# A GpSimd subtraction made by an accumulating DMA, and two more tiles split into high and low parts

## The chip, the cores and the metric

One core of one Trainium2 chip. The metric is the device time of one execution in microseconds; the time before is the median of three runs.

## The reference

A compressed interaction network of three layers over 512 samples with 32 fields and embedding dimension 16. Cut to what is computed:

```python
x = x0                                             # [512, 32, 16]
for (W, b), split in zip(params, (True, True, False)):
    z = einsum('bhd,bmd->bhmd', x, x0).reshape(B, h * 32, D)
    xk = relu(einsum('oc,bcd->bod', W, z) + b[None, :, None])    # 128 rows
    if split: x, xk = xk[:, :64], xk[:, 64:]
    else:     x = xk
    results.append(xk)
y = sum(concatenate(results, axis=1), axis=2) @ Wo.T + bo        # [512, 1]
```

## The kernel before

The 512 samples times 16 dimensions are 8192 columns, done in 16 chunks of 512. The products z of a layer are rows; 128 of them by 512 columns are a tile, and four tiles are a group. Per chunk layer 1 has one group (it uses the symmetry of x with itself, hence a fifth, quarter tile of squares), layers 2 and 3 have four each. In iteration i the kernel does layer 1 of chunk i, layer 2 of chunk i-1 and layer 3 of chunk i-2, in this order: nine groups, called positions 0 (layer 1), 1 to 4 (layer 2) and 5 to 8 (layer 3). All five engines run their own program over the same sequence of groups and meet at semaphores; every program is in order, and groups have running numbers q.

A tile is multiplied with its weights in one of two ways. A native tile is a plain fp32 matmul (L990). A split tile is taken apart: the high part zh is the product rounded to fp32r, the low part zl the rest, and three fp32r matmuls add high x weights-high (L979), high x weights-low (L981) and low x weights-high (L999). `SPLIT` says how many tiles of each group are split (the last ones of the four), `BY_DVE` whether the last of these is made by VectorE: that tile's product goes to PSUM (`zx_ps`, in a bank by `ZX_BANK`), ScalarE rounds it and VectorE itself subtracts (L812); its matmuls are L985 and L1003. The parts zh and zl have room for three tiles in a ring slot (`PARTS`); where a group needs a fourth, `FOURTH` gives it one of two buffers apart.

The life of a group: VectorE multiplies (L713) into z, ScalarE rounds to zh (L561), GpSimd subtracts zl = z - zh (L664) for the tiles that are not VectorE's, TensorE does the high matmuls, then the native ones, then the low ones, and signals `front_used` after the native and `group_used` after the low ones. z, zh and zl are rings of `RING` = 3 slots, so the group that is written takes the slot of q - 3. The waits that keep this order are, ahead of VectorE's product and ahead of GpSimd's subtraction:

```python
dve.wait_ge(zl_ready, splits_before(q - RING + 1))
dve.wait_ge(front_used, splits_before(q - RING + 1))
...
pool.wait_ge(group_used, q - (RING - 1))
pool.wait_ge(zh_ready, splits_before(q) + 1)
```

Between these ScalarE copies the factors to PSUM (L470, L464), applies bias and relu (L508, L519); VectorE sums results over the embedding dimension (L675). SyncE loads, per iteration: the spread of layer 1's result over partitions (a_rep, L401, two of 256 KB), the next fields (shifted, L376 and L378), the spread of layer 2's result, and the next chunk's second factors (b_fac, L391, 2048 KB), which wait until all products of the iteration are made. GpSimd issues no DMA. The first groups (`NATIVE`) are all native; the middle iterations are a loop on every engine, the first four and the last ones are written out.

Of the kernel before, what the change touches and what calls it, by code (L numbers as in the profile page):

```python
# [38 lines left out]
F32 = mybir.dt.float32  # L39
# [19 lines left out]

SPLIT = {1: (2,), 2: (3, 3, 3, 3), 3: (3, 4, 3, 4)}
BY_DVE = {1: (1,), 2: (1, 0, 1, 0), 3: (1, 1, 1, 1)}
DRAIN_SPLIT, DRAIN_BY_DVE = (3, 3, 3, 3), (1, 0, 1, 0)
ZX_BANK = {0: 0, 1: 1, 3: 0, 5: 0, 6: 1, 7: 0, 8: 1}
FOURTH = {6: 0, 8: 1}
X_TILE = {2: 3, 3: 3}
POOL_TILE = {1: (2,), 2: (1, 1, 1, 1), 3: (1, 0, 1, 0)}
QUARTER = {1: 1, 2: 0, 3: 0}
ROWS = 2 * Q  # L70
PARTS = 3
ZT = 4
# [92 lines left out]
def splits_before(q):  # L165

    return q - natives_before(q)


def natives_before(q):  # L170

    return sum(n < q for n in NATIVE) if isinstance(q, int) else len(NATIVE)


def i_is(i, number):
# [36 lines left out]
def slot_of(i, k):  # L212

    return (groups_before(i) + k) % RING if isinstance(i, int) else k % RING
# [15 lines left out]
def cin_kernel(nc, xt, xb, x0, pick, rep, w1, w2, w3, cols, bo, out):  # L230
    with ExitStack() as ctx:
# [3 lines left out]
        def sem(name):  # L235
            return ctx.enter_context(nc.semaphore(name))
# [93 lines left out]
        z_ready = sem("z_ready")  # L330
        zh_ready = sem("zh_ready")
        zl_ready = sem("zl_ready")
        zx_ready = sem("zx_ready")
        zxh_ready = sem("zxh_ready")
        zxl_ready = sem("zxl_ready")
# [124 lines left out]
        def _(act):  # L460
# [91 lines left out]
            def body(i):  # L552
                here = {step[0]: (step, k) for k, step in enumerate(steps(i))}
                for pos in positions(i):
                    if pos in here and not is_native(here[pos][0][3]):
                        (pos, layer, g, q, e), k = here[pos]
                        slot, (native, end, by_dve) = slot_of(i, k), parts_of(i, layer, g)


                        act.wait_ge(z_ready, q + 1)  # L560
                        nc.scalar.activation(zh[:, slot, 0:end - native, :], z[:, slot, native:end, :], ACT.Copy  # L561
                                             ).then_inc(zh_ready, 1)
                        if layer == 1:
                            squares(i, slot, end - native)
                        elif by_dve:
                            act.wait_ge(zx_ready, products_before(i, k) + 1)
                            nc.scalar.activation(dve_part("high", pos, slot, end - native), zx_ps[:, ZX_BANK[pos], :], ACT.Copy  # L567
                                                 ).then_inc(zxh_ready, 1)

                    if i_is(i, 0):
                        if pos == 0:
                            first_results()
                            round_w(2, 0)
                            a_to_psum(2, 1, 0)
                            round_w(2, 1)
                        continue
                    if i_is(i, 1):  # L580
                        if pos == 3:
                            round_w(3, 0)
                        if pos == 4:
                            act.wait_ge(b0_made, 2 * GT)
                            x_to_psum(1)
                            round_w(3, 1)
                        if pos == 0:
                            x_to_sbuf(2, 0)
                        continue
                    if i_is(i, 2):  # L590
                        if pos == 5:
                            x_to_sbuf(1, 1)
                            a_to_psum(3, 1, 0)
                        if pos == 6:
                            results_to_sbuf(2, 0)
                            results_to_sbuf(1, 1)
                        if pos == 7:

                            act.wait_ge(z_ready, groups_before(2) + 2)
                            x_to_psum(2)  # L600
                            a_to_psum(2, 0, 1)
                        if pos == 0:
                            a_to_psum(2, 1, 1)
                        if pos == 2:
                            y_to_sbuf(1, 2)
                        if pos == 4:
                            x_to_psum(3)
                            a_to_psum(2, 0, 2)
                        continue
                    if pos == 0 and i_is(i, NCHUNK):  # L610
                        act.wait_ge(z_ready, groups_before(i))
                        act.wait_ge(zx_ready, products_before(i))
                    if pos == 0 and exists(i - 1):
                        a_to_psum(2, 1, i - 1)
                    if pos == 1 and i_is(i, 3):
                        y_to_sbuf(2, 1)
                    if pos == 3 and exists(i - 2):
                        a_to_psum(3, 0, i - 2)
                    if pos == 5 and exists(i - 2):
                        a_to_psum(3, 1, i - 2)  # L620
                    if pos == (6 if i_is(i, NCHUNK + 1) else 3) and exists(i - 3):
                        y_to_sbuf(3, i - 3)
                    if pos == 4 and exists(i):
                        y_to_sbuf(1, i)
                    if pos == 5 and exists(i + 1):
                        x_to_psum(i + 1)
                    if pos == 7 and exists(i):
                        a_to_psum(2, 0, i)
                    if pos == (6 if i_is(i, NCHUNK) else 8 if i_is(i, 3) else 7) and exists(i - 1):
                        y_to_sbuf(2, i - 1)  # L630
# [7 lines left out]
        @block.gpsimd  # L638
        def _(pool):
            nc.gpsimd.memset(ones[:], 1.0).then_inc(ones_set, 1)  # L640
            nc.gpsimd.memset(pooled3[:], 0.0).then_inc(zeros_set, 1)

            def split_w(layer, part):

                pool.wait_ge(w_rounded[layer], part + 1)
                tiles = split_part(layer, part)
                nc.gpsimd.tensor_tensor(wl[layer][:, tiles, :], w_raw[layer][:, nat[layer]:, :][:, tiles, :],
                                        wh[layer][:, tiles, :].bitcast(F32), ALU.subtract).then_inc(w_split[layer], 1)

            split_w(2, 0)  # L650
            split_w(2, 1)

            def body(i):
                for k, (pos, layer, g, q, e) in enumerate(steps(i)):
                    if i_is(i, 1) and pos == 4:
                        split_w(3, 0)
                        split_w(3, 1)
                    if is_native(q):
                        continue
                    slot, (native, end, by_dve) = slot_of(i, k), parts_of(i, layer, g)  # L660
                    if not isinstance(q, int) or q >= RING:
                        pool.wait_ge(group_used, q - (RING - 1))
                    pool.wait_ge(zh_ready, splits_before(q) + 1)
                    nc.gpsimd.tensor_tensor(zl[:, slot, 0:end - native, :], z[:, slot, native:end, :],  # L664
                                            zh[:, slot, 0:end - native, :].bitcast(F32), ALU.subtract
                                            ).then_inc(zl_ready, 1)

            iterate(pool, body, NCHUNK + 1)

        @block.vector  # L670
        def _(dve):
# [53 lines left out]
            def product(i, step, k, held):  # L725
# [30 lines left out]
                if is_native(q - RING):  # L756
                    dve.wait_ge(group_used, q - (RING - 1))
                elif not isinstance(q, int) or q >= RING:

                    dve.wait_ge(zl_ready, splits_before(q - RING + 1))  # L760
                    dve.wait_ge(front_used, splits_before(q - RING + 1))

                if is_native(q):
# [20 lines left out]
                if layer > 1:  # L784
                    multiply(z[:, slot, 0:end, :], factor, others[:, 0:end, :]).then_inc(z_ready, 1)
                else:
                    pool = POOL_TILE[layer][g]
                    multiply(z[:, slot, native:end, :], factor, others[:, pool:pool + end - native, :]
                             ).then_inc(z_ready, 1)
                if by_dve and layer > 1:  # L790
                    done = e - held
# [83 lines left out]
        def _(pe):  # L875
# [54 lines left out]
            def body(i):  # L930
                for k, (pos, layer, g, q, e) in enumerate(steps(i)):
# [38 lines left out]


                    by_pool = end - native
                    pool = POOL_TILE[layer][g] if by_dve else native
                    places = [(t, splits.index((g, pool + t))) for t in range(by_pool)]
                    x_part = end - native
                    x_weights = splits.index((g, X_TILE[layer])) if by_dve and layer > 1 else None
# [16 lines left out]
                    if i_is(i, 1) and layer == 1:  # L993
                        first_rows(2, slice(0, CH), (x_ready[2], 1)).then_inc(a_in_psum[3][0], 1)
                    last = g == GROUPS[layer] - 1
                    pe.wait_ge(zl_ready, splits_before(q) + 1)
                    for t, w in places:
                        end_here = last and not by_dve and t == by_pool - 1
                        mm = nc.tensor.matmul(y, wh[layer][:, w, :], zl[:, slot, t, :], start=False, stop=end_here)  # L999
# [71 lines left out]
```

## Time and profile before

| | us |
|---|---|
| median of 3 runs (lowest, highest) | 451.32 (449.9, 453.33) |
| the profiled execution | 449.82 |
| its span in the trace | 448.0 |
| TensorE busy | 438.9 |
| VectorE busy | 421.0 |
| GpSimd busy | 404.6 |
| ScalarE busy | 330.2 |

The span goes from the first instruction of the program to the last. A busy engine is one that executes an instruction; TensorE's matmuls are pipelined, so its busy time is read with the starts of its matmuls. PE is TensorE, PEld its weight loads, DVE VectorE, ACT ScalarE, POOL GpSimd, SP SyncE.

### The profile page before, as it was taken

The page shows a single profiled execution, that of the slowest core. Times are in us where ns is not written, and L with a number is a line of the kernel's source. Part 1 is how long each engine was busy: PE and PEld are TensorE (multiplying, and loading weights), DVE is VectorE, ACT ScalarE, POOL GpSimd, SP SyncE. Part 2 cuts the span into 40 slices and gives each one's busy share as a digit, 9 for nine tenths or more (in the row PEclk, how much of TensorE's full clock was granted, in tenths as well). Part 3 has the DMA queues.
Part 4 walks back from the last instruction along what each step waited for, and adds up shares of the span by engine and source line. Part 5 has one row for each costly group of instructions (what it writes and reads, how often), then busy time and mean ns, then how long its engine had stood idle before and what let it go on. Part 6 is the DMA issues. An engine that isn't in the chain of part 4 may idle for free.

```text
span 448.0 us, 5968 instructions
## 1 busy us (share of the span) xinstructions
PE 438.9 (98%) x1648; PEld 306.0 (68%) x1648; DVE 421.0 (94%) x405; ACT 330.2 (74%) x433; POOL 404.6 (90%) x148
## 2 busy tenths in 40 slices
PE   7897999999999999999999999999999999999998
PEld 3544677767777677777767777777777777776774
DVE  3759989999999999999999999999999999999997
ACT  4526788869688795968869687886968788685662
POOL 0354999999999999999999999999999999998995
PEclk9999999999999999999999999999999999999999
DMA  8919758576737275583727557273765824331100
GB/s 306 314 30 263 288 165 256 151 227 165 236 91 230 86 206 183 160 238 72 228 99 194 203 158 239 58 220 121 183 214 136 251 47 124 124 57 39 29 20 0
DMA packets 17441, 71.80 MB, mean 160 GB/s; under 512 B 2067, under 2 KB 2323, under 8 KB 13332
## 3 DMA queue, kind: packets, MB, share of 16 engines
q1 hardware_dynamic: 17140, 70.99, 53.8%
q10 hardware_dynamic: 288, 0.66, 0.5%
q8 instruction: 6, 0.10, 0.1%
q14 instruction: 7, 0.06, 0.0%
HBM read 55.38 MB, written 0.00 MB: 124 GB/s over the span
## 4 chain that ended last, share of the span: by engine, by line
PE 86%; DVE 6%; issue 2%; ACT 2%; POOL 2%; DMA 1%; SPq 0%; DVEq 0%; POOLq 0%
PE y_ps L990 22%; PE y_ps L999 16%; PE y_ps L979 15%; PE y_ps L981 15%; PE y_ps L985 8%; PE y_ps L1003 5%; DVE z L713 3%; PE y_ps L957 3%; POOL zl L664 2%; DMA w_raw<-pick_dram 1%; DVE a_rep L698 1%; ACT zh L561 1%; DVE zx_ps L713 1%; DVE zl L812 1%; PE a_ps L906 1%
## 5 line engine op out<-in xcount | busy, mean ns | idle before, releaser
L664 POOL TENSOR_TENSOR zl<-z,zh 128x1024 fp32r<-128x1024 f32 (+1 forms) x138 | 396.1, 2908 | 20.6 <-ACT zh L561 19.7
L713 DVE TENSOR_TENSOR z<-a_ps,b_fac 128x1536 f32<-128x1536 f32 (+3 forms) x135 | 245.3, 1823 | 12.7 <-PE a_ps L906 7.1
L561 ACT ACTIVATE zh<-z 128x1024 fp32r<-128x1024 f32 (+1 forms) x138 | 172.6, 1250 | 92.6 <-DVE z L713 92.2
L999 PE MATMUL y_ps<-zl,w_high 128*128 128x512 f32 x338 | 142.7, 518 | 1.9 <-POOL zl L664 1.9
L979 PE MATMUL y_ps<-zh,w_high 128*128 128x512 f32 x338 | 133.0, 394 | 0.6 <-ACT zh L561 0.6
L981 PE MATMUL y_ps<-zh,w_low 128*128 128x512 f32 x338 | 132.1, 391 | 0.0
L999 PEld LDWEIGHTS y_ps<-zl,w_high 128*128 128x128 f32 x338 | 63.1, 188 | 61.4 <-issue 49.1
L990 PE MATMUL y_ps<-z,w_raw 128*128 128x512 f32 x190 | 96.8, 591 | 0.0
L979 PEld LDWEIGHTS y_ps<-zh,w_high 128*128 128x128 f32 x338 | 63.5, 188 | 15.7 <-issue 1.7
L981 PEld LDWEIGHTS y_ps<-zh,w_low 128*128 128x128 f32 x338 | 63.5, 188 | 14.4 <-issue 0.2
L713 DVE TENSOR_TENSOR zx_ps<-a_ps,b_fac 128x512 f32<-128x512 f32 x89 | 61.3, 689 | 0.0
L812 DVE TENSOR_TENSOR zl<-zx_ps,zh 128x512 fp32r<-128x512 f32 x61 | 41.4, 679 | 0.0
L990 PEld LDWEIGHTS y_ps<-z,w_raw 128*128 128x128 f32 x190 | 35.7, 188 | 7.9
L470 ACT ACTIVATE a_ps<-a_rep 128x512 f32<-128x512 f32 x62 | 36.7, 593 | 2.0 <-DMA a_rep<-x_sb 2.0
L713 DVE TENSOR_TENSOR z<-x_ps,shifted 128x1024 f32<-128x1024 f32 x30 | 35.1, 1212 | 1.5 <-ACT x_ps L464 1.4
L519 ACT ACTIVATE results<-y_ps,cols_sb 64x512 f32<-64x512 f32 (+2 forms) x48 | 32.2, 673 | 5.8 <-PE y_ps L999 5.0
L567 ACT ACTIVATE zh<-zx_ps 128x512 fp32r<-128x512 f32 x61 | 35.7, 585 | 0.4
L990 PE MATMUL y_ps<-z,w_sum 128*128 128x512 f32 x60 | 28.2, 592 | 0.0
L508 ACT ACTIVATE x_sb<-y_ps,cols_sb 64x512 f32<-64x512 f32 x31 | 20.9, 675 | 6.0 <-PE y_ps L1003 3.9
L985 PE MATMUL y_ps<-zh,w_low 128*128 128x512 f32 x61 | 24.0, 394 | 0.0
L1003 PE MATMUL y_ps<-zl,w_high 128*128 128x512 f32 x61 | 23.9, 392 | 0.0
L985 PE MATMUL y_ps<-zh,w_high 128*128 128x512 f32 x61 | 23.9, 392 | 0.0
(75 smaller groups left out, 286.4 us busy)
## 6 DMA issues: line engine op xcount, KB each, us to landing
b_fac<-xb_dram SPq DMA_DIRECT2D x13, 2048.0 KB, 10.4
a_rep<-x_sb SPq DMA_DIRECT2D x62, 256.0 KB, 4.0
shifted<-xt_dram SPq DMA_DIRECT2D x15, 1024.0 KB, 6.9
b_fac<-xb_dram SPq DMA_DIRECT2D x4, 1024.0 KB, 10.4
shifted<-xt_dram SPq DMA_DIRECT2D x15, 256.0 KB, 7.9
shifted<-x_dram SPq DMA_DIRECT2D x2, 512.0 KB, 6.1
w_raw<-w_dram SPq DMA_DIRECT2D x1, 640.0 KB, 6.9
w_raw<-w_dram SPq DMA_DIRECT2D x1, 576.0 KB, 7.1
```

Source lines behind the costliest of these rows:

```text
L470: nc.scalar.activation(a_ps[:, half, :], a_rep[layer][:, half, :], ACT.Copy).then_inc(a_in_psum[layer][half], 1)
L561: nc.scalar.activation(zh[:, slot, 0:end - native, :], z[:, slot, native:end, :], ACT.Copy).then_inc(zh_ready, 1)
L567: nc.scalar.activation(dve_part("high", pos, slot, end - native), zx_ps[:, ZX_BANK[pos], :], ACT.Copy).then_inc(zxh_ready, 1)
L664: nc.gpsimd.tensor_tensor(zl[:, slot, 0:end - native, :], z[:, slot, native:end, :], zh[:, slot, 0:end - native, :].bitcast(F32), ALU.subtract
L713: return nc.vector.tensor_tensor(dst, factor.unsqueeze(1).to_broadcast(list(dst.shape)), others, ALU.mult)
L812: nc.vector.tensor_tensor(low, zx_ps[:, ZX_BANK[pos], :], high.bitcast(F32), ALU.subtract).then_inc(zxl_ready, 1)
L979: nc.tensor.matmul(y, wh[layer][:, w, :], zh[:, slot, t, :], start=(g == 0 and t == 0), stop=False)
L981: nc.tensor.matmul(y, wl[layer][:, w, :], zh[:, slot, t, :], start=False, stop=False)
L985: mm = nc.tensor.matmul(y, weights[layer][:, x_weights, :], dve_part("high", pos, slot, x_part), start=False, stop=False)
L990: mm = nc.tensor.matmul(y, w_raw[layer][:, (natives + splits).index((g, t)), :], z[:, slot, t, :], start=False, stop=False)
L999: mm = nc.tensor.matmul(y, wh[layer][:, w, :], zl[:, slot, t, :], start=False, stop=end_here)
L1003: mm = nc.tensor.matmul(y, weights, dve_part("low", pos, slot, x_part), start=False, stop=last)
```

## The change

Two more tiles a chunk are split: the second group of layer 2 and the first of layer 3 become wholly split. The groups of layer 2 whose last tile is VectorE's are now the second and third, not the first and third. GpSimd has then three tiles at positions 1, 2, 4, 5, 6 and 8 and two at 0, 3 and 7. At position 6 (`ADDED`) it no longer subtracts: ScalarE first writes minus the rounded product into zl, and GpSimd issues a DMA that adds the product z to it, 128 partitions by 1536 fp32 (768 KB). TensorE's low matmuls of that group and VectorE's product three groups later wait for the DMA (`zl_added`) in place of the subtraction. `FOURTH` and `ZX_BANK` follow, `POOL_TILE` (a different choice of tiles for GpSimd) falls away, GpSimd's program is written out for all iterations in place of a loop, and the counts of subtractions are reckoned anew.

```diff
--- before.py
+++ after.py
@@ -59,14 +59,14 @@
 
 
 
-SPLIT = {1: (2,), 2: (3, 3, 3, 3), 3: (3, 4, 3, 4)}
-BY_DVE = {1: (1,), 2: (1, 0, 1, 0), 3: (1, 1, 1, 1)}
+SPLIT = {1: (2,), 2: (3, 4, 3, 3), 3: (4, 4, 3, 4)}
+BY_DVE = {1: (1,), 2: (0, 1, 1, 0), 3: (1, 1, 1, 1)}
 DRAIN_SPLIT, DRAIN_BY_DVE = (3, 3, 3, 3), (1, 0, 1, 0)
-ZX_BANK = {0: 0, 1: 1, 3: 0, 5: 0, 6: 1, 7: 0, 8: 1}
-FOURTH = {6: 0, 8: 1}
+ZX_BANK = {0: 0, 2: 1, 3: 0, 5: 0, 6: 1, 7: 0, 8: 1}
+FOURTH = {2: 0, 5: 1, 6: 0, 8: 1}
 X_TILE = {2: 3, 3: 3}
-POOL_TILE = {1: (2,), 2: (1, 1, 1, 1), 3: (1, 0, 1, 0)}
 QUARTER = {1: 1, 2: 0, 3: 0}
+ADDED = 6
 ROWS = 2 * Q
 PARTS = 3
 ZT = 4
@@ -170,6 +170,39 @@
 def natives_before(q):
 
     return sum(n < q for n in NATIVE) if isinstance(q, int) else len(NATIVE)
+
+
+def added_before(i, pos):
+
+    if isinstance(i, int) and i < 2:
+        return 0
+    order = positions(i)
+    return i - 2 + (order.index(pos) > order.index(ADDED))
+
+
+def subtractions_before(i, k):
+
+    def of(steps_of):
+        return sum(step[0] != ADDED and not is_native(step[3]) for step in steps_of)
+
+    here = of(steps(i)[:k]) if isinstance(i, int) else k - sum(pos < k for pos in (ADDED,))
+    if isinstance(i, int) and (i < 3 or i > NCHUNK):
+        return here + sum(of(steps(n)) for n in range(i))
+    return i * (PER_ITER - 1) + (sum(of(steps(n)) for n in range(3)) - 3 * (PER_ITER - 1) + here)
+
+
+def last_of(i, count):
+
+    earlier = [step[0] for step in (steps(i - 1) if isinstance(i, int) else steps(i))]
+    return earlier[len(earlier) - count:]
+
+
+def ring_before(i, k):
+
+    here = [step[0] for step in steps(i)]
+    if k >= RING:
+        return here[k - RING]
+    return last_of(i, RING - k)[0]
 
 
 def i_is(i, number):
@@ -330,6 +363,8 @@
         z_ready = sem("z_ready")
         zh_ready = sem("zh_ready")
         zl_ready = sem("zl_ready")
+        minus_zh_ready = sem("minus_zh_ready")
+        zl_added = sem("zl_added")
         zx_ready = sem("zx_ready")
         zxh_ready = sem("zxh_ready")
         zxl_ready = sem("zxl_ready")
@@ -558,6 +593,10 @@
 
 
                         act.wait_ge(z_ready, q + 1)
+                        if pos == ADDED:
+                            act.wait_ge(group_used, q - (RING - 1))
+                            nc.scalar.activation(zl[:, slot, 0:end - native, :], z[:, slot, native:end, :], ACT.Copy,
+                                                 scale=-1.0).then_inc(minus_zh_ready, 1)
                         nc.scalar.activation(zh[:, slot, 0:end - native, :], z[:, slot, native:end, :], ACT.Copy
                                              ).then_inc(zh_ready, 1)
                         if layer == 1:
@@ -658,6 +697,11 @@
                     if is_native(q):
                         continue
                     slot, (native, end, by_dve) = slot_of(i, k), parts_of(i, layer, g)
+                    if pos == ADDED:
+                        pool.wait_ge(minus_zh_ready, i - 1)
+                        nc.gpsimd.dma_start(zl[:, slot, 0:end - native, :].bitcast(F32), z[:, slot, native:end, :],
+                                            accum_op=ALU.add).then_inc(zl_added, 16)
+                        continue
                     if not isinstance(q, int) or q >= RING:
                         pool.wait_ge(group_used, q - (RING - 1))
                     pool.wait_ge(zh_ready, splits_before(q) + 1)
@@ -665,7 +709,8 @@
                                             zh[:, slot, 0:end - native, :].bitcast(F32), ALU.subtract
                                             ).then_inc(zl_ready, 1)
 
-            iterate(pool, body, NCHUNK + 1)
+            for i in range(NCHUNK + 2):
+                body(i)
 
         @block.vector
         def _(dve):
@@ -757,7 +802,11 @@
                     dve.wait_ge(group_used, q - (RING - 1))
                 elif not isinstance(q, int) or q >= RING:
 
-                    dve.wait_ge(zl_ready, splits_before(q - RING + 1))
+                    if ring_before(i, k) == ADDED:
+                        dve.wait_ge(zl_added, (added_before(i, pos) if i_is(i, 2) else i - 2) * 16)
+                    done = (subtractions_before(i, k - RING + 1) if k >= RING - 1 else
+                            subtractions_before(i, 0) - len([pos for pos in last_of(i, RING - 1 - k) if pos != ADDED]))
+                    dve.wait_ge(zl_ready, done)
                     dve.wait_ge(front_used, splits_before(q - RING + 1))
 
                 if is_native(q):
@@ -784,8 +833,7 @@
                 if layer > 1:
                     multiply(z[:, slot, 0:end, :], factor, others[:, 0:end, :]).then_inc(z_ready, 1)
                 else:
-                    pool = POOL_TILE[layer][g]
-                    multiply(z[:, slot, native:end, :], factor, others[:, pool:pool + end - native, :]
+                    multiply(z[:, slot, native:end, :], factor, others[:, native:end, :]
                              ).then_inc(z_ready, 1)
                 if by_dve and layer > 1:
                     done = e - held
@@ -970,7 +1018,7 @@
 
 
                     by_pool = end - native
-                    pool = POOL_TILE[layer][g] if by_dve else native
+                    pool = native
                     places = [(t, splits.index((g, pool + t))) for t in range(by_pool)]
                     x_part = end - native
                     x_weights = splits.index((g, X_TILE[layer])) if by_dve and layer > 1 else None
@@ -993,7 +1041,10 @@
                     if i_is(i, 1) and layer == 1:
                         first_rows(2, slice(0, CH), (x_ready[2], 1)).then_inc(a_in_psum[3][0], 1)
                     last = g == GROUPS[layer] - 1
-                    pe.wait_ge(zl_ready, splits_before(q) + 1)
+                    if pos == ADDED:
+                        pe.wait_ge(zl_added, (i - 1) * 16)
+                    else:
+                        pe.wait_ge(zl_ready, subtractions_before(i, k) + 1)
                     for t, w in places:
                         end_here = last and not by_dve and t == by_pool - 1
                         mm = nc.tensor.matmul(y, wh[layer][:, w, :], zl[:, slot, t, :], start=False, stop=end_here)
```

## Rows read from the trace of the kernel before

**Rows 1.** The page: span; busy time (share), instructions of each engine.

```profile
span 448.0 us, 5968 instructions
...
PE 438.9 (98%) x1648; PEld 306.0 (68%) x1648; DVE 421.0 (94%) x405; ACT 330.2 (74%) x433; POOL 404.6 (90%) x148
```

**Rows 2.** The page, chain of waits: shares by engine, then by line.

```profile
PE 86%; DVE 6%; issue 2%; ACT 2%; POOL 2%; DMA 1%; SPq 0%; DVEq 0%; POOLq 0%
PE y_ps L990 22%; PE y_ps L999 16%; PE y_ps L979 15%; PE y_ps L981 15%; PE y_ps L985 8%; PE y_ps L1003 5%; DVE z L713 3%; PE y_ps L957 3%; POOL zl L664 2%; DMA w_raw<-pick_dram 1%; DVE a_rep L698 1%; ACT zh L561 1%; DVE zx_ps L713 1%; DVE zl L812 1%; PE a_ps L906 1%
```

**Rows 3.** Stretches: two chunks; the time after a b_fac load.

```profile
core 0: us, PE busy (x) PEld busy (x) DVE busy (x) ACT busy (x) POOL busy (x), PEclk, DMA share, GB/s
194.33:220.70 26.37, 26.37 (x102) 18.98 (x101) 26.04 (x25) 20.75 (x28) 25.83 (x10) 1.00 0.58 169
220.70:247.08 26.38, 26.38 (x102) 18.98 (x101) 26.04 (x26) 20.77 (x28) 25.77 (x10) 1.00 0.58 168
218.20:228.70 10.50, 10.50 (x41) 7.53 (x41) 10.37 (x10) 6.72 (x10) 9.98 (x5) 1.00 0.80 245
```

**Rows 4.** Chain of work, 214 to 222 us: start, duration, what.

```profile
216.79 0.46 PE y_ps L985 x2
217.26 0.70 PE y_ps L999 x3
...
219.56 0.86 PE y_ps L990 x2
220.42 0.45 PE y_ps L999 x2
```

**Rows 5.** Groups by form, GpSimd: busy us, mean ns, idle us before.

```profile
L664 POOL TENSOR_TENSOR zl<-z,zh 128x1536 fp32r<-128x1536 f32 x62 | 218.3, 3521 | 19.0 <-ACT zh L561 18.2
L664 POOL TENSOR_TENSOR zl<-z,zh 128x1024 fp32r<-128x1024 f32 x76 | 182.2, 2408 | 1.6 <-ACT zh L561 1.6
```

**Rows 6.** Timeline of SyncE's issues: start, duration in us.

```profile
216.55 1.22 SPq L401 DMA_DIRECT2D a_rep<-x_sb  x2
218.28 0.76 SPq L391 DMA_DIRECT2D b_fac<-xb_dram  x1
...
235.55 0.82 SPq L376 DMA_DIRECT2D shifted<-xt_dram  x1
236.58 1.24 SPq L378 DMA_DIRECT2D shifted<-xt_dram  x1
```

**Rows 7.** Timeline of ScalarE: start, duration in us.

```profile
210.92 1.49 ACT L561 ACTIVATE zh<-z 128x1536 fp32r<-128x1536 f32 x1
...
213.78 1.06 ACT L561 ACTIVATE zh<-z 128x1024 fp32r<-128x1024 f32 x1 [0.89 <-DVE z L713]
```

**Rows 8.** Timeline of VectorE: start, duration in us.

```profile
220.70 1.76 DVE L713 TENSOR_TENSOR z<-a_ps,b_fac 128x1536 f32<-128x1536 f32 x1
...
223.63 2.28 DVE L713 TENSOR_TENSOR z<-a_ps,b_fac 128x2048 f32<-128x2048 f32 x1
```

**Rows 9.** The page, DMA issues: count, KB each, us to landing.

```profile
b_fac<-xb_dram SPq DMA_DIRECT2D x13, 2048.0 KB, 10.4
a_rep<-x_sb SPq DMA_DIRECT2D x62, 256.0 KB, 4.0
shifted<-xt_dram SPq DMA_DIRECT2D x15, 1024.0 KB, 6.9
```

**Rows 10.** Tile a_rep: its DMAs, issue to landing over the whole span.

```profile
DMA to landing us min/median/max: 3.5/4.0/5.0
```

**Rows 11.** DMA issues between 216.4 and 218.2 us.

```profile
a_rep<-x_sb SPq DMA_DIRECT2D x2, 256.0 KB, 4.1
```


## Prediction

> **What bounds the kernel now.** I read the busy shares first [rows 1]: TensorE 98%, VectorE 94%, GpSimd 90%, ScalarE 74%. Averages over a whole span do not say who waits for whom, so next the chain of waits [rows 2]: 86% of what set the end is TensorE, and GpSimd stands for 2%. Then two whole chunks from the steady middle by stretch [rows 3]: a chunk takes 26.37 us, TensorE is busy for all of it, VectorE for 26.04, GpSimd for 25.8, ScalarE for 20.8. So TensorE is the bound, and GpSimd and VectorE follow it within 0.6 us. The reader should see that nothing can be moved onto either of them for free, and that taking time off TensorE alone is worth at most what the next one leaves.
>
> The groups go through a ring of three buffers. One group's life is: VectorE's product, ScalarE's rounding (high part), GpSimd's remainder (low part), TensorE. TensorE runs a group's high matmuls, then its native ones, then its low ones. VectorE may write group q only after TensorE has finished the high and native matmuls of group q-3 and the remainder of q-3 is made (the waits ahead of the product). I call the first low matmul of position 6 "low6".
>
> **The change, part by part.**
>
> *TensorE.* A native tile takes 0.86 us (two instructions); a split tile takes three passes: two passes last 0.46, three low ones 0.69 to 0.70, so 0.23 each and 0.69 a tile [rows 4]. Two tiles per chunk go over: 2 x (0.86 - 0.69) = 0.34 us less. TensorE alone would then need 26.37 - 0.34 = 26.03 us a chunk. Position 7 keeps a native tile: high 6 x 0.23, native 0.86, so 2.24 us before its low part.
>
> *GpSimd.* A subtraction of three tiles takes 3.52 us, of two 2.41 [rows 5]. Before, a chunk has four of three and five of two (26.1 us by these means, 25.8 busy). After, positions 1, 2, 4, 5 and 8 have three, 0, 3 and 7 two, and position 6 has only the DMA: 5 x 3.52 + 3 x 2.41 = 24.8 us and the issue. On occupancy alone this fits under 26.03 if issuing costs up to 1.2 us; SyncE's issues take 0.6 to 1.24 us each [rows 6]. So the sums of work favour the change.
>
> *VectorE.* Layer 2 still gives it two fourth tiles a chunk and as many products; positions 1 and 2 only change places. Nothing in the sum. The second buffer of its fourth tiles now serves positions 5 and 8, three groups apart like the ring, so it adds no earlier wait.
>
> *ScalarE.* Per chunk one more rounding of three tiles (minus the high part, 1.49 us) and two of two tiles become three, one of three stays: about 2 x (1.49 - 1.06) = 0.86 more [rows 7]. 20.8 + 1.5 + 0.9 = 23.2 us, under 26. Its new wait, for the ring slot to be used up, falls 0.7 us after the high part of position 3 is done, long before the product it rounds; what queues behind it (the high part of position 6) is covered by the same product. I cost it at nothing, but the 1.49 us stand in line ahead of the DMA, below.
>
> *The wait that is added.* The low part of position 6 used to be ready 3.52 us after GpSimd took it up. Now it is ready L after: the issue, the transfer, and its signal. Two wait for it: TensorE at low6, with everything of positions 7, 8, 0 queued behind in its program, and VectorE ahead of the product of the next position 0, whose ring slot is that of position 6.
>
> How much L fits? First without GpSimd's queue. Let F be the end of the high part of position 3. TensorE reaches low6 after low 3 (0.69), position 4 (native 0.86 and 9 x 0.23: 2.93), position 5 (0.23 x 12 = 2.76) and high 6 (8 x 0.23 = 1.84): F + 8.2. VectorE starts the product 0.28 us after F (product at 220.70, first low matmul of position 7 at 220.42) [rows 4, 8], it takes 1.76, the negated rounding 1.49, signals 0.1: F + 3.6. So L may be 4.6 us. With GpSimd's queue it is less. Let D be the landing at which TensorE goes on. Low 6 (4 x 0.23) and the high part of 7 (2.24) end at D + 3.2; 0.28 later VectorE starts position 1, now four tiles, 2.28 us: D + 5.7. ScalarE's 1.49 and signals: D + 7.3. From there GpSimd has positions 1, 2, 3, 4, 5: 4 x 3.52 + 2.41 = 16.5 us, with no gap (each of their roundings is there before, counted the same way): D + 23.8. Only then can it issue the DMA of the next position 6. So the period is 23.8 + L once that exceeds 26.03: free up to L = 2.2 us, no worse than before up to 2.6.
>
> *L* is what the trace of before does not show: no DMA there is issued by GpSimd and none accumulates. The nearest rows, from the start of the issue to the landing [rows 9]: 256 KB between places of SBUF 4.0 us (3.5 at best [rows 10]), 1024 KB 6.9 us, 2048 KB 10.4 us. The last two give 3.5 us per 1024 KB and 3.4 us that do not grow, and 256 KB would be 4.3 by them, close to its row. The new DMA moves 768 KB: 3.4 + 2.6 = 6.0 us as a copy. It must also read its destination; as 1536 KB that is 8.6. Ends: 4.0 and 10.4. I take 6.0, the copy of its size, since its rows also hold what other transfers cost; no row says what the addition costs inside the transfer.
>
> Period 23.8 + 6.0 = 29.8, that is 3.4 us more than 26.37. There are sixteen such DMAs, so fifteen intervals: 15 x 3.4 = 51. The profiled execution took 449.82 us (span 448.0 and 1.8 around it), so 449.8 + 51 = 501 us; the median of the runs is 1.5 higher, which I leave out. The ends by the same sum: L = 4.0 gives 27.8, +1.4 x 15 = 21, so 471; 8.6 gives 32.4, 540; 10.4 gives 34.2, 567.
>
> The rows say 4.0 us for 256 KB and 10.4 for 2048 KB. The Trainium skill, "DMA: Bandwidth & Descriptors", section "Anatomy of one DMA — SWDGE (gpsimd) path", fits about 2.0 us plus bytes over 436 GB/s for DMAs issued from GpSimd, which is 3.8 us for 768 KB, an estimate; by it the period would be 27.6 and the time 468 us. That formula gives 2.6 us and 6.8 us for the two rows' sizes, less than either, so I keep to the rows.
>
> **The rivals.**
>
> *It lands in time, and the kernel is faster.* If issue and signal together stay under 2.2 us, every landing is ahead of low6 and TensorE alone sets the period: 15 x 0.34 = 5.1 us off, 444.7. It decides at L = 2.2; at 2.6 the time is as before. For it: GpSimd's and TensorE's sums above fit. Against: the shortest SBUF to SBUF transfer, a third of the size, took 3.5 us. It needs GpSimd's DMA to be much quicker than SyncE's, or GpSimd to run further ahead than I count; with the 4.6 us of the chain without its queue, L = 4.0 would also be free. 0.13, and 0.05 for a time within 1%.
>
> *The transfer is shared.* SyncE issues the two 256 KB spreads at 216.55 and the 2048 KB load at 218.28, after the product of position 8 [rows 6]; the new DMA, issued from about position 6's rounding (210.9 to 212.4 before [rows 7]), and delayed with it, lies beside them. In the 10.5 us after that load the DMA engines are 80% busy, against 58% over a chunk [rows 3]. With the destination read as well L would be 8.6 to 10.4: 540 to 567 us. The Trainium skill, same page, section "Issuing engines are not separate DMA queues", states that DMAs of all issuers interleave on the same 16 engines. That rule speaks for this rival, and no run of before has two issuers at once to show it. Against: the spreads, issued 1.7 us before the same load, still land in 4.1 us [rows 11]. 0.20.
>
> **How the numbers follow.** Forecast 501 us, L between 4.0 and 8.6, chance 0.62; own range 471 to 540. Shared transfer 0.20, in time 0.13, no difference 0.05. The three runs of before spread over 0.8%, so 1% (4.5 us) is about what can be told from no change. Faster 0.13, same 0.05, slower 0.82. To leave out no more than 2 in 10 the range goes from 450 (below it the faster case) to 550 (above it the part of the shared case with L over 9.2): 450 to 550.
>
> **What would show it.** Right: TensorE waits once a chunk ahead of the low matmuls, the releaser named is the DMA on the low part, some 3 to 4 us each; GpSimd's subtractions keep 3.52 and 2.41 us; GpSimd becomes idle ahead of position 1, released by ScalarE's rounding; the period is about 30 us; the DMA's issue-to-landing row shows about 6 us. TensorE's busy time falls by some 5 us. Wrong: no such wait and a period near 26.0 means the landing fits; a wait on GpSimd's subtractions in place of the DMA means the issue fills GpSimd's queue; a landing time over 9 us means sharing or the addition sets it.

## The result, and the profile after

The change made the kernel slower: 562.0 us (561.3 to 562.6, four runs) against 451.4 (449.9 to 453.3), ratio 1.245 with an interval of 1.240 to 1.249. The forecast was 501 us with a range of 450 to 550 us. It had the sign and the loop that sets the period; the time lies above its range.

The page of the profiled execution, to be read beside [rows 1, 2, 9]: span, busy time of each engine, chain of waits by engine and line, and the row of the new DMA (count, size, us from issue to landing).

```profile
span 559.8 us, 6050 instructions
...
PE 473.8 (85%) x1676; PEld 331.1 (59%) x1676; DVE 421.4 (75%) x405; ACT 363.6 (65%) x449; POOL 393.5 (70%) x148
...
POOL 27%; PE 23%; DMA 23%; issue 11%; DVE 9%; ACT 5%; DVEq 0%; SPq 0%; POOLq 0%
POOL zl L708 27%; DMA zl<-z 22%; DVE z L758 8%; PE y_ps L1050 5%; ACT zh L600 4%; PE y_ps L1038 4%; PE y_ps L1027 3%; PE y_ps L1029 3%; PE y_ps L1033 2%; PE y_ps L1005 2%; PE y_ps L1054 1%; DMA w_raw<-pick_dram 1%; ACT zl L598 1%; PE zx_ps L967 0%; PE a_ps L954 0%
...
zl<-z POOLq DMA_DIRECT2D x16, 768.0 KB, 7.7
```

TensorE has 28 matmul records more and is busy 85% in place of 98%; of the chain it holds 23% in place of 86%, and GpSimd's subtractions and the landing of the DMA hold half. The landing took 7.7 us. The waits name who waited for it (us in total, times, longest):

```profile
PEld y_ps L1050 <- DMA zl<-z: 79.3, 16, 11.1
PE y_ps L1050 <- DMA zl<-z: 71.5, 16, 10.7
...
DVE z L758 <- DMA zl<-z: 37.0, 10, 4.5
```

All sixteen landings were waited for by TensorE, as forecast, and ten of them by VectorE's product of the next position 0 too. One turn of the loop in the chain of waits (start, us, what), from a DMA to the last subtraction before the next one:

```profile
230.03 7.55 DMA zl<-z
...
237.62 1.65 PE y_ps L1050 x3
...
242.26 0.98 PE y_ps L1038 x2
...
243.43 2.30 DVE z L758
...
245.76 1.50 ACT zh L600
...
247.39 2.23 POOL zl L708
...
256.76 2.70 POOL zl L708
...
260.23 3.46 POOL zl L708
```

This is the loop of the prediction, link by link: DMA, low and high passes of TensorE, product, rounding, five subtractions, next DMA at 263.69. The subtractions take 16.3 us as reckoned (16.5). Two links are longer: the DMA has 7.55 us for 6.0, and from the landing to the end of position 7's native tile TensorE takes 5.66 us (237.58 to 243.24) for 3.2. The stretches tell why the second (columns as in [rows 3]): while the DMA is under way TensorE is busy 3.0 of 7.5 us; in the 5.7 us after the landing its granted clock is 0.58 in the mean, and ten passes come 0.43 us apart where they came 0.23 before; then the clock is back at 1.00.

```profile
230.10:237.60 7.50, 3.04 (x12) 2.18 (x12) 3.55 (x4) 5.70 (x9) 5.27 (x4) 0.86 0.99 227
237.60:243.30 5.70, 5.68 (x14) 4.18 (x14) 2.95 (x3) 2.58 (x4) 3.72 (x2) 0.58 0.97 341
243.30:263.70 20.40, 20.09 (x79) 14.48 (x77) 19.55 (x18) 14.61 (x16) 16.29 (x6) 1.00 0.27 72
```

0.43 and 0.23 us are the passes at the lower and the higher of its two levels, 1.2 and 2.4 GHz. A period then is 9.8 (landing to the subtraction of position 1) + 16.3 + 7.55 = 33.7, the measured distance of the two DMAs.

The 111.8 us by which the span grew, from the starts on GpSimd of position 6's work: before at 39.83, 81.34, 397.58 and 433.88 us (first, second, fourteenth, last), after (timeline: start, us, what):

```profile
41.60 1.01 POOL L702 DMA_DIRECT2D zl<-z  x1 [9.79 <-ACT zl L598]
...
97.64 0.90 POOL L702 DMA_DIRECT2D zl<-z  x1
...
499.82 0.85 POOL L702 DMA_DIRECT2D zl<-z  x1
...
543.63 0.87 POOL L702 DMA_DIRECT2D zl<-z  x1 [1.55 <-ACT zl L598]
```

Up to the first it is 1.8 us; between first and second 56.0 against 41.5, 14.5 more; the next twelve intervals 33.5 against 26.35 in the mean, 85.9 more; behind the fourteenth 9.6. So the equal intervals of the forecast hold roughly, but for the first one.

### The profile page after: what moved, and what is told of

It is laid out like the page before. It is cut to its first block, busy times and chain, and to the rows that moved or that the text cites. A ratio compares the mean times of both kernels' runs of the same rounds, so it can differ in the third digit from the quotient of the medians.

```text
span 559.8 us, 6050 instructions
## 1 busy us (share of the span) xinstructions
PE 473.8 (85%) x1676; PEld 331.1 (59%) x1676; DVE 421.4 (75%) x405; ACT 363.6 (65%) x449; POOL 393.5 (70%) x148
## 4 chain that ended last, share of the span: by engine, by line
POOL 27%; PE 23%; DMA 23%; issue 11%; DVE 9%; ACT 5%; DVEq 0%; SPq 0%; POOLq 0%
POOL zl L708 27%; DMA zl<-z 22%; DVE z L758 8%; PE y_ps L1050 5%; ACT zh L600 4%; PE y_ps L1038 4%; PE y_ps L1027 3%; PE y_ps L1029 3%; PE y_ps L1033 2%; PE y_ps L1005 2%; PE y_ps L1054 1%; DMA w_raw<-pick_dram 1%; ACT zl L598 1%; PE zx_ps L967 0%; PE a_ps L954 0%
## 5 line engine op out<-in xcount | busy, mean ns | idle before, releaser
L708 POOL TENSOR_TENSOR zl<-z,zh 128x1024 fp32r<-128x1024 f32 (+1 forms) x122 | 371.5, 3063 | 129.0 <-ACT zh L600 126.5
L600 ACT ACTIVATE zh<-z 128x1024 fp32r<-128x1024 f32 (+1 forms) x138 | 184.3, 1335 | 161.3 <-DVE z L758 160.8
L1050 PE MATMUL y_ps<-zl,w_high 128*128 128x512 f32 x366 | 150.7, 516 | 77.6 <-DMA zl<-z 71.5
L1029 PEld LDWEIGHTS y_ps<-zh,w_low 128*128 128x128 f32 x366 | 72.6, 198 | 16.8 <-issue 0.2
L1038 PE MATMUL y_ps<-z,w_raw 128*128 128x512 f32 x134 | 72.5, 623 | 0.0
L860 DVE TENSOR_TENSOR zl_fourth<-zx_ps,zh_fourth 128x512 fp32r<-128x512 f32 x58 | 39.7, 684 | 9.9 <-ACT zh_fourth L606 9.8
L606 ACT ACTIVATE zh_fourth<-zx_ps 128x512 fp32r<-128x512 f32 x58 | 33.9, 584 | 0.3
L598 ACT ACTIVATE zl<-z 128x1536 fp32r<-128x1536 f32 x16 | 23.7, 1482 | 4.7 <-DVE z L758 4.7
L1054 PE MATMUL y_ps<-zl_fourth,w_high 128*128 128x512 f32 x58 | 26.0, 448 | 0.0
L720 DVE TENSOR_REDUCE pooled<-results 128x512 f32 (+3 forms) x34 | 22.5, 662 | 3.4 <-ACT results L554 3.4
## 6 DMA issues: line engine op xcount, KB each, us to landing
b_fac<-xb_dram SPq DMA_DIRECT2D x4, 1024.0 KB, 12.6
```

The costliest lines, as they stand in the source:

```text
L860: nc.vector.tensor_tensor(low, zx_ps[:, ZX_BANK[pos], :], high.bitcast(F32), ALU.subtract).then_inc(zxl_ready, 1)
L1029: nc.tensor.matmul(y, wl[layer][:, w, :], zh[:, slot, t, :], start=False, stop=False)
L1038: mm = nc.tensor.matmul(y, w_raw[layer][:, (natives + splits).index((g, t)), :], z[:, slot, t, :], start=False, stop=False)
L1054: mm = nc.tensor.matmul(y, weights, dve_part("low", pos, slot, x_part), start=False, stop=last)
```

## The experiments

All are edits of the changed kernel unless said; the kernel before took 449.4 to 451.3 us beside them.

**E1, no DMA.** GpSimd's branch for position 6 is empty, and the two waits on the landing are on `minus_zh_ready` (TensorE's is shown):

```diff
-                        pe.wait_ge(zl_added, (i - 1) * 16)
+                        pe.wait_ge(minus_zh_ready, i - 1)
```

> The changed kernel without the DMA: ScalarE still writes minus the high part, and TensorE and VectorE wait for that alone; the addition of z is left out. If the wait for the landing is the whole cost, TensorE sets the period again at about 26.0 us and the time is 444 to 448 us, with no wait ahead of the low matmuls of position 6. If the two splits, the extra pass on ScalarE or the new order of layer 2 cost by themselves, it stays above 455 us.

465.4 us, ratio 1.034 (1.033 to 1.036). With the landing gone 97 of the 111 us are gone, but it is not 445, and it is slower than before. The rest had to be sought in the edits that the forecast took as free.

**E11, no DMA and no added pass of ScalarE** (the edit of E1, and the pass only in the first such group).

> E1 without ScalarE's pass for minus the high part either (from the second such group on; the low part of position 6 keeps what lay in its slot, so the remainder of three tiles is left out). In E1 ScalarE ran without a gap from position 5 to 0 and GpSimd waited for it at position 8. If that pass is what E1 lost, the period falls from 27.3 to 26.0-26.4 us and the time to 445 to 450 us. If the splits or the new order of layer 2 cost, it stays at about 465 us.

458.8 us, ratio 1.019 (1.017 to 1.021). The pass costs 6.6 us of E1, so it was not covered; but 9 us stay.

**E12, E11 on the splits of before** (`SPLIT`, `BY_DVE`, `ZX_BANK` and `FOURTH` as before the change).

> E11 (no DMA, no added pass) on the splits of before: of the change only the missing remainder of position 6 is left. If E11's 459 us come from GpSimd's four subtractions of three tiles on the way round the ring, which the two more splits brought, TensorE is the bound again: 26.3 us a chunk, 447 to 451 us. If E11's loss lies in what the two kernels share at position 6, it stays near 459 us.

450.8 us, ratio 1.003 (1.002 to 1.004). So the 8 us between E11 and E12 come with the two more splits and the new places of VectorE's tiles, which were not taken apart: where TensorE has less work the kernel is slower. The chain of waits of E11 shows the loop (start, us, what):

```profile
203.58 2.22 POOL zl L705
...
216.39 3.52 POOL zl L705
219.96 0.97 PE y_ps L1047 x3
...
225.35 0.87 PE y_ps L1035 x2
226.42 2.30 DVE z L755
228.75 1.50 ACT zh L600
230.38 2.23 POOL zl L705
```

From the subtraction at 203.58 to that at 230.38 are 26.8 us, more than the 26.03 that the forecast gave TensorE: GpSimd's positions 1 to 5 run back to back to 219.9, TensorE does its passes of positions 5, 6 and 7 to 226.2, then VectorE's product, now of four tiles at position 1, and ScalarE's rounding of three. No DMA is in it. In E12 the chain of a whole chunk is TensorE alone, as before the change. The stretches of E11 and of E12, one chunk each:

```profile
203.58:230.38 26.80, 26.40 (x104) 19.26 (x103) 25.90 (x26) 21.61 (x27) 24.62 (x8) 1.00 0.57 158
```

```profile
202.40:228.77 26.37, 26.37 (x103) 18.98 (x102) 26.08 (x26) 20.79 (x27) 22.38 (x8) 1.00 0.59 170
```

In E11 GpSimd is busy 24.6 of 26.8 us and bounds all the same: the time that it saves at position 6 it stands idle right behind, since the next rounding isn't there earlier, and it lacks it in positions 1 to 5, which now have four subtractions of three tiles in place of two.

**E2, GpSimd's subtraction back at position 6**, without the added pass.

> The changed kernel with GpSimd's subtraction back at position 6 and without the pass that writes minus the high part. GpSimd then has six of 3.50 and three of 2.40 us, 28.2 us a chunk, and becomes the bound: 450 + 15 x 1.7 = 475 us, TensorE's granted clock near 1. If the splits are what costs, it is above 500 us.

471.0 us (one run), GpSimd busy all of a chunk's 27.9 us. So the DMA did take work off GpSimd, and with ScalarE's added pass it still cost 91 us more than that work.

**E3, the DMA alone**, on the splits of before.

> The DMA at position 6 on the splits of before. By the loop: landing to the subtraction of position 1 about 9.0 us (TensorE at the lower clock, product 1.75, rounding 1.06), subtractions of positions 1 to 5 14.2, landing 7.6: 30.8 us a chunk, 450 + 15 x 4.4 = 516 us. If the splits cause the loss, the DMA alone costs little: under 470 us.

559.0 us (one run): 109 us of the change's 112 come without any new split. The expectation was 43 us short: the landing took 9.7 us (median) in place of 7.6, and the loop leads over the subtraction of position 2, not 1, 12.9 us behind the landing. So the 109 us are not a part of the 112; they show that the DMA needs no new split to cost as much. Why it lands later than in the changed kernel was not tested.

**E4, a plain copy in place of the accumulation.**

```diff
-                                            accum_op=ALU.add).then_inc(zl_added, 16)
+                                            ).then_inc(zl_added, 16)
```

> The changed kernel with the same DMA as a plain copy from GpSimd (the addition is left out, so the low part becomes z itself). If reading the destination makes the landing 7.6 instead of 6.0 us, the landing falls by about 1.5 us and the time to about 540 us. If the other transfers or GpSimd's issue set it, the landing stays at 7 to 8 us and the time at 560 us.

527.3 us (one run). The row of the DMA, and its issues' time on GpSimd with the landings' spread:

```profile
zl<-z POOLq DMA_DIRECT2D x16, 768.0 KB, 6.2
```

```profile
L702 POOL DMA_DIRECT2D zl<-z x16: 570/570/699, 40.0 to 511.2; - x16
...
DMA to landing us min/median/max: 3.5/6.2/12.4
```

The copy's landing of 6.2 us is what the forecast had reckoned for its size (6.0); the accumulation costs 1.5 us more in the median, and 2.3 between the quickest landings of the two kernels (5.8 and 3.5). The time fell by 35 us, 12 more than 15 x 1.5. TensorE also waits less, and its clock is lower for less time (0.942 over the span against 0.915).

**E6, SyncE's loads behind the landing.**

```diff
+                    sp.wait_ge(zl_added, (i - 1) * 16)
                     load_b(i + 1)
+                if exists(i + 2):
+                    load_x(i + 2)
```

> The changed kernel with SyncE's loads of shifted and b_fac held back until the DMA of position 6 has landed; all that they fill is used an iteration later. In E10, with nothing beside it but the tail of a load, the same DMA landed in 5.7 us. If sharing is what makes it 7.7 us here, it lands in about 5.7 and the period falls by 2.0 us: 562 - 30 = 532 us. If the DMA is slow by itself, it stays at 7.7 us and 562 us.

537.1 us (two runs), ratio 1.194; the accumulating DMA lands in 5.9 us:

```profile
DMA to landing us min/median/max: 5.7/5.9/13.7
```

So 1.8 us of the 7.7 are sharing with the loads. That agrees with the rule of the Trainium skill, "DMA: Bandwidth & Descriptors", section "Issuing engines are not separate DMA queues", that DMAs of all issuers interleave on the same engines. By the fit of the same page of the Trainium skill, section "Anatomy of one DMA — SWDGE (gpsimd) path", 768 KB take 3.8 us, an estimate. The quickest plain copy of E4, 3.5 us, comes to that; the quickest accumulating landing, 5.7 us, does not, and the measurement decides.

**E7, the clock held up.** 18 matmuls of zero weights ahead of TensorE's wait:

```diff
+                        for _ in range(FILL):
+                            nc.tensor.matmul(y, zeros[:], wh[layer][:, 0:4, :], start=False, stop=False)
                         pe.wait_ge(zl_added, (i - 1) * 16)
```

> The changed kernel with 18 matmuls of zero weights (4.1 us) ahead of TensorE's wait for the landing; they add nothing. If the passes of 0.43 us after the landing come from the clock that falls in the wait, they become 0.23, the period loses 2.5 us and the time is about 525 us. If not, it stays at 560 us.

543.3 us (one run). The passes behind the landing in TensorE's timeline (start, us; L1049 is the fill, of which the first matmul lies ahead of the window):

```profile
229.65 4.13 PE L1049 MATMUL y_ps<-w_high,zeros 128*128 128x512 f32 x17
234.47 0.96 PE L1055 MATMUL y_ps<-zl,w_high 128*128 128x512 f32 x3 [0.69 <-DMA zl<-z]
235.26 0.40 PE L1059 MATMUL y_ps<-zl_fourth,w_high 128*128 128x512 f32 x1
235.50 0.40 PE L1030 MATMUL y_ps<-zh,w_high 128*128 128x512 f32 x1
235.73 0.39 PE L1032 MATMUL y_ps<-zh,w_low 128*128 128x512 f32 x1
```

They start 0.23 us apart in place of 0.43, with a landing of 7.8 us (median) where it was 7.7. So the wait costs twice, once itself and once in the clock: 1.7 us a chunk (32.0 against 33.7) and 19 us in all, half of what was expected. In the chunk shown, the time from the landing to the end of position 7's native tile falls by 2.2 us, from 5.66 to 3.50, and the landing is 0.5 us longer, 8.0.

**E8, E6 and a fill of ten together.**

> E6 with ten matmuls of zero weights ahead of TensorE's wait (2.3 us), so that its clock doesn't fall. If the landing and the clock are the two terms that were too small, both together give the period of the forecast, 23.8 + 5.7 = 29.5 us and a bit for the 0.3 us that the fill may overrun: 495 to 510 us. If a further term was missed, it stays above 520 us.

516.3 us (two runs), ratio 1.148. The chain of waits, one turn:

```profile
219.06 5.83 DMA zl<-z
...
224.94 0.96 PE y_ps L1056 x3
...
228.58 2.30 DVE z L762
230.91 1.50 ACT zh L603
...
232.54 2.22 POOL zl L712
...
245.42 3.46 POOL zl L712
248.88 5.83 DMA zl<-z
```

The period is 29.8 us, the forecast's 23.8 + 6.0. The time is still 15 us above the forecast's, outside what was expected: the first interval, from the first DMA at 40.2 to the second at 98.9 us, lasts 58.7 us against 41.5 before. There the DMA lands in 13.6 us, in the changed kernel in 13.9. Some 3 us of that interval are the edit's own: the chain of waits leads there through a load of shifted that SyncE, held back, issues only at 84.29 and that lands 12.3 us later, and GpSimd sits idle for 2.8 us ahead of its second DMA. The issues at 41 to 42 us of the changed kernel:

```profile
shifted<-xt_dram SPq DMA_DIRECT2D x1, 1024.0 KB, 12.6
zl<-z POOLq DMA_DIRECT2D x1, 768.0 KB, 13.9
shifted<-xt_dram SPq DMA_DIRECT2D x1, 256.0 KB, 14.7
```

The DMA lies beside loads of the start. The two that are shown land in 12.6 and 14.7 us, where in the kernel before, without the DMA, they took 9.1 and 10.2.

**E5, one tile in place of three.**

> The changed kernel with a DMA of one tile instead of three (256 KB; of the other two tiles the low part stays minus the high part). If the landing has a part that does not shrink with size, it stays above 4 us and the period is 33.8 - 7.6 + 4.5 = 30.7 us, 515 us. If it is all size, it lands in 2.6 us and the time is below 490 us.

509.9 us (one run), landing 5.2 us in the median, 3.3 at best. A third of the bytes saves a third of the landing: most of it does not shrink with size, and 5.2 us are still far above the 2.2 that the forecast found free in the loop.

**E9, z and the low part of position 6 outside the rings, its low matmuls behind position 8.**

> The DMA with z and the low part of position 6 in places outside the rings (over weights that are dead by then), and TensorE's three low matmuls of position 6 moved behind position 8; VectorE doesn't wait for the landing. The drain subtracts on GpSimd. The landing has about 9 us from the issue instead of 3. If the exposed landing is the cause, the DMA stays (16 engines as busy, landing 7 to 8 us) and the loss goes: TensorE bound at 26.0 us, 444 to 449 us, faster than before by about 1%. If the DMA costs by contention or by GpSimd's queue, it stays above 455 us.

476.2 us, ratio 1.057 (1.054 to 1.059). The landing (8.1 us) is waited for once, in the first chunk, for 1.1 us, and 86 us of the loss are gone; the kernel is still slower than before. GpSimd's timeline, one chunk (start, us, [idle before, released by]):

```profile
227.37 0.86 POOL L726 DMA_DIRECT2D apart_zl<-w_raw  x1
229.10 2.42 POOL L731 TENSOR_TENSOR zl<-z,zh 128x1024 fp32r<-128x1024 f32 x1 [0.87 <-ACT zh L624]
232.85 15.18 POOL L731 TENSOR_TENSOR zl<-z,zh 128x1536 fp32r<-128x1536 f32 x5 [1.34 <-ACT zh L624]
248.41 7.01 POOL L731 TENSOR_TENSOR zl<-z,zh 128x1536 fp32r<-128x1536 f32 x2 [0.37 <-ACT zh L624]
```

After its DMA GpSimd waits 0.87 and 1.34 us for ScalarE's roundings of positions 7 and 8, and is then late in the positions that follow: 27.96 us a chunk. The loop runs from the subtraction of position 8 (204.89) over TensorE's native tiles of position 0 to VectorE's products, and from there over ScalarE, which has no gap from position 4 to the rounding of position 8 (ends 232.72) and has the added pass in this stretch (start, us, what):

```profile
213.03 1.76 DVE L781 TENSOR_TENSOR z<-a_ps,b_fac 128x1536 f32<-128x1536 f32 x1 [1.43 <-PE y_ps L1067]
```

```profile
218.80 1.49 ACT L624 ACTIVATE zh<-z 128x1536 fp32r<-128x1536 f32 x1 [1.34 <-DVE z L781]
```

E1 has the same loop without a DMA, 27.27 us. The difference of 0.69 us is what the three low matmuls of position 6 take, which now stand behind position 8 and so in the loop. So in a steady chunk no cost of the DMA is seen beyond its wait; what is left in E9 is the loop of ScalarE's added pass.

**E10, E9 with position 2 in place of 6.**

> E9 with the DMA at position 2 in place of 6 (low matmuls behind position 4), where ScalarE has 1 to 2 us of idle time a group in E1. If E9 lost by ScalarE's pass in its full stretch, GpSimd's waits at positions 7 and 8 go and the time is 445 to 452 us. If the DMA itself slows GpSimd or the loads, it stays at about 470 us.

472.6 us, ratio 1.051 (1.049 to 1.052). The DMA lands in 5.7 us there; GpSimd waits 0.46 and 1.9 us for the roundings of positions 3 and 4. The expectation was wrong: more room for ScalarE's pass did not bring GpSimd's idle time back. Its chain of waits closes a loop like that of E11, 27.64 us from GpSimd's subtraction of position 4 (217.36) over TensorE, VectorE's product of four tiles and ScalarE's rounding to the next one (245.00).

No version beat the kernel before.

## Why the prediction was wrong

- *The bound of before, the sign, the wait that is added, who waits*: right. Landing waits at all sixteen low parts, 4.5 us in the mean, VectorE held at ten of the next positions 0, GpSimd idle ahead of position 1 for the rounding, subtractions of 3.50 and 2.40 us, as before [rows 5].
- *"Low 6 and the high part of 7 end at D + 3.2"*: this step failed. It took TensorE's passes at 0.23 us from a stretch in which TensorE never waited [rows 4]; behind the wait that the same prediction added they take 0.43. Measured D + 5.7; with the fill (E7) D + 3.5, which gives 1.7 us of the period back. By the same step *"TensorE's busy time falls by some 5 us"* failed: it rose by 35 us, from 438.9 to 473.8.
- *"I take 6.0"*: the term was too small, 7.55 to 7.7. As a copy the price was right (6.2 in E4); the addition is 1.5, and sharing 1.8 of what the accumulating DMA takes (E6). The rival "the transfer is shared", at 0.20, had both, with 8.6 to 10.4 us and 540 to 567: the time lies in that, but by luck: the landing was shorter than it says, and it had no term for the clock. The rival's remark that nothing before has two issuers at once is not so: ScalarE issues two loads beside SyncE's in the first 1.7 us, which land in 4.7 and 3.9 us.
- *"15 intervals"*: the first was 14.5 us longer, not 3.4, with a landing of 13.9 us among the loads of the start, 6.2 over the median. No term stood for a DMA that meets other traffic than the steady one.
- With the clock and the landing the loop gives 33.7 us, and with the first interval the time. With the landing and the clock put back (E8) the period is the forecast's 29.8.
- *"Free up to L = 2.2 us", and 444.7 us for the rival that lands in time*: wrong, though it did not move the forecast. With no landing at all the kernel takes 458.8 (E11) to 465.4 us (E1). Two steps of mine made it: *"the sums of work favour the change"*, where the same five subtractions that I put on the loop bound it without a DMA as well (26.8 us in E11; by my own prices low 5, high 6, low 6, the front of 7, the product, the rounding and the subtractions add up to 26.6, over TensorE's 26.03), and *"I cost it at nothing"* for ScalarE's pass, on its sum over a chunk (23.2 of 26 us), where it has no gap from position 5 to 0 (6.6 us, E1 against E11).
- *GpSimd's issue*: 0.88 us, inside the 0.6 to 1.24 of SyncE's rows [rows 6].

## What to carry to other kernels

A subtraction of 3.5 us that is given to a DMA comes back after 5.7 to 7.7 us, so count the slack from the last step that the ring lets go to the first matmul that needs it, before counting the work that an engine is spared. Where an edit makes TensorE wait, price what follows at the lower clock too. And time that an engine is spared in one position is of use only if its next input is there earlier: follow the ring, not the sum of busy time.

## What was not expected of the hardware

- The accumulating DMA of 768 KB within SBUF took 5.7 us at best and 13.9 among the loads of the start; as a plain copy 6.2 beside the same loads (3.5 at best). GpSimd is held 0.88 us by its issue, 0.57 by that of the copy.
- A wait of 4.4 us on TensorE was followed by ten passes 0.43 us apart before the clock was back at 1.00.
- One accumulating DMA of 256 KB from GpSimd landed in 5.2 us (median), where SyncE's copies of that size took 4.0 [rows 9].
